# Fused cross-attention and FFN: value products in sets of 4, 3, 3 and 4, with loads, stores and FFN tiles in other slots

## The diff under test

The seven products of a pair lay in four slots, in parts of 4, 4, 2 and 4 tiles; they now lie in the slots -4, -1, 0 and +3 of the pair in parts of 4, 3, 3 and 4 tiles (the first pair's first part and the last pair's last part are split over two slots). Their weights and sums are loaded in slots of their own. The two LoRA tiles go to slots 14 and 17 of a block, the four FFN tiles to slots 17 and 18, two in each, beside outputs; their stores are issued one slot later. The context pieces come one slot earlier, and five of the sixteen rounds that mix weights later. The last load of output weights is issued in the last slot ahead of a store, not behind it.

```diff
--- before.py
+++ after.py
@@ -42,8 +42,8 @@
 LEAD, FFN = 0, 1
 
 
-FFN_SUMS, FFN_PIECES, FFN_TURNS, LORA, DENSE = (5, 6), (7, 8, 11, 12), (9, 10, 13, 14), (15, 16), (17, 18, 19, 20)
-X_LOAD, LEAD_SUMS, LEAD_PIECES, LEAD_TURNS = 21, (22, 25), (21, 22, 25, 26), (25, 26, 29, 30)
+FFN_SUMS, FFN_PIECES, FFN_TURNS, LORA, DENSE = (5, 6), (7, 8, 11, 12), (9, 10, 13, 14), (14, 17), (17, 18)
+X_LOAD, LEAD_SUMS, LEAD_PIECES, LEAD_TURNS = 20, (22, 25), (20, 21, 24, 25), (25, 26, 29, 30)
 LEAD_CHUNKS = (0, 2, 1, 3)
 CONSTANTS, LORA_LOAD, LORA_PIECES = (6, 7, 8, 9, 10), 11, (13, 14)
 WARM_UP = 10
@@ -77,8 +77,8 @@
 def dense_at(n):
     b, s = divmod(n, H)
     if b == BLOCKS - 1:
-        return (b - 1, 0) if n == LAST else None
-    return (b - 1, DENSE.index(s)) if 0 < b < BLOCKS and s in DENSE else None
+        return (b - 1, (0,)) if n == LAST else None
+    return (b - 1, ((0, 1), (2, 3))[DENSE.index(s)]) if 0 < b < BLOCKS and s in DENSE else None
 
 
 def piece_at(n):
@@ -103,18 +103,24 @@
 SUM_SIDE = {6: (0, 0), 7: (0, 1), 5: (1, 1), 3: (1, 0)}
 WEIGHT_SIDE = {1: (0, 0), 2: (0, 2), 3: (1, 2)}
 MIXED_SIDE = {6: (1, 1), 7: (0, 1), 4: (1, 0), 5: (0, 0)}
-T_ROUNDS = [*range(33, 52, 2), *range(61, 72, 2)]
-S_ROUNDS = [H * b + s for b in (1, 2) for s in (22, 26)]
+T_ROUNDS = [*range(33, 52, 2), 61, 65, 69, 72, 77, 80]
+S_ROUNDS = [H * b + s for b in (1, 2) for s in LEAD_PIECES[1::2]]
 ROUNDS = sorted(T_ROUNDS + S_ROUNDS)
 
 
 def products_at(n):
 
     for u in range(FIRST_PAIR, PAIRS):
-        first = 2 * G * u - (3 if u % 4 == 0 else 5)
-        slots = (first, first + 1, 2 * G * u - 1, 2 * G * u)
+        at = 2 * G * u
+        slots = {at - 4: ((1, 0), (1, 1), (2, 0), (2, 1)), at - 1: ((6, 0), (6, 1), (7, 0)),
+                 at: ((7, 1), (4, 0), (4, 1)), at + 3: ((5, 0), (5, 1), (3, 0), (3, 1))}
+        if u == FIRST_PAIR:
+            slots[at - 3], slots[at - 2] = slots[at - 4][:2], slots[at - 4][2:]
+            del slots[at - 4]
+        if u == PAIRS - 1:
+            slots[at + 3], slots[at + 4] = slots[at + 3][:2], slots[at + 3][2:]
         if n in slots:
-            return u, ((1, 2), (6, 7), (4,), (5, 3))[slots.index(n)]
+            return u, slots[n]
     return None
 
 
@@ -165,10 +171,10 @@
     if lora_at(n):
         found += [("lora", *lora_at(n))]
     if dense_at(n):
-        found += [("dense", *dense_at(n))]
+        found += [("dense", dense_at(n)[0], t) for t in dense_at(n)[1]]
     if products_at(n):
         u, products = products_at(n)
-        found += [("w", u, p, t) for p in products for t in range(2)]
+        found += [("w", u, p, t) for p, t in products]
     return found
 
 
@@ -508,8 +514,6 @@
 
             def load_product(number):
 
-                if number >= len(PRODUCTS) * (PAIRS - FIRST_PAIR):
-                    return
                 u, p = FIRST_PAIR + number // len(PRODUCTS), PRODUCTS[number % len(PRODUCTS)]
                 if number < 2:
                     sp.wait_ge(vo_ps, NUMBER["v", 2 * FIRST_PAIR - 1, PB - 1] + 1)
@@ -543,18 +547,30 @@
                              ).then_inc(sums_in[at], 16)
 
             def product_loads(n):
+
+                u, i = n // (2 * G), n % (2 * G)
                 if n == 2 * G * FIRST_PAIR - 4:
                     load_product(0)
                     load_product(1)
-                if products_at(n):
-                    u, products = products_at(n)
-                    if products == (1, 2):
-                        load_sums(u, 6)
-                        load_sums(u, 7)
-                    for p in products:
-                        load_product(product_number(u, p) + 2)
-                        if p in (6, 7):
-                            load_sums(u, 5 if p == 6 else 3)
+                if FIRST_PAIR <= u + 1 < PAIRS:
+                    if i == (6 if u + 1 == FIRST_PAIR else 5):
+                        load_product(product_number(u + 1, 6))
+                        load_product(product_number(u + 1, 7))
+                    if i == (5 if u + 1 == FIRST_PAIR else 6):
+                        load_sums(u + 1, 6)
+                        load_sums(u + 1, 7)
+                    if i == 7:
+                        load_product(product_number(u + 1, 4))
+                if FIRST_PAIR <= u < PAIRS:
+                    if i == 1:
+                        load_product(product_number(u, 5))
+                        load_product(product_number(u, 3))
+                    if i == 2:
+                        load_sums(u, 5)
+                        load_sums(u, 3)
+                    if i == 3 and u + 1 < PAIRS:
+                        load_product(product_number(u + 1, 1))
+                        load_product(product_number(u + 1, 2))
 
             def store(b, t):
                 emptied(sp, ("dense", b, t))
@@ -598,14 +614,18 @@
                     bias(n // 2 + 1)
                 if n > 0:
                     raw_pair(n + 1)
+                product_loads(n)
+                if n == LAST:
+                    pair_back(SLOTS)
                 at = piece_at(n)
                 if n == LORA_LOAD:
                     piece(2)
                     piece(3)
                 elif at and not (at[1] == "context" and b > 0):
                     piece(at[0] + 2)
-                if dense_at(n):
-                    store(*dense_at(n))
+                if dense_at(n - 1):
+                    for t in dense_at(n - 1)[1]:
+                        store(dense_at(n - 1)[0], t)
                 if s == X_LOAD and b < BLOCKS - 1:
                     if b == 0:
                         sp.wait_ge(wv_lo, C)
@@ -624,9 +644,7 @@
                         mix_saved(r)
                         piece(8 * (i // 2 + 1) + 6 + 2 * (i % 2))
                         piece(8 * (i // 2 + 1) + 7 + 2 * (i % 2))
-                product_loads(n)
-            pair_back(SLOTS)
-            for t in range(1, PB):
+            for t in range(PB):
                 store(END - 1, t)
             for t in range(PB):
                 store(END, t)
@@ -719,9 +737,8 @@
             def products(n, k):
                 if products_at(n):
                     u, found = products_at(n)
-                    for p in found[k:k + 1]:
-                        for t in range(2):
-                            product(u, p, t)
+                    for p, t in found[2 * k:2 * k + 2]:
+                        product(u, p, t)
 
             def output(g, t):
                 job = ("o", g, t)
@@ -815,7 +832,8 @@
                 if lora_at(n):
                     lora_inner(*lora_at(n))
                 if dense_at(n):
-                    dense(*dense_at(n))
+                    for t in dense_at(n)[1]:
+                        dense(dense_at(n)[0], t)
                 products(n, 0)
                 scores(n)
                 products(n, 1)
@@ -944,10 +962,10 @@
 
             def products(n):
 
-                if products_at(n) and products_at(n)[1][0] == 1:
-                    u = products_at(n)[0]
-                    g, half = 2 * u + 1, 1
-                    for t in range(2):
+                u, found = products_at(n) or (None, ())
+                g, half = (2 * u + 1, 1) if found else (0, 0)
+                for p, t in found:
+                    if p == 1:
                         act.wait_ge(v_lo, V_READ[g, half])
                         act.wait_ge(vo_ps, NUMBER["w", u, 1, t] + 1)
                         act.activation(values_f[:, v_block(g, half), t, :], bank_of(("w", u, 1, t))[:, :],
@@ -1136,21 +1154,19 @@
                     return
                 u, found = products_at(n)
                 fourth, second, third, top = (2 * u + 1, 1), (2 * u + 1, 0), (2 * u, 1), (2 * u, 0)
-                for p in found[k:k + 1]:
+                for p, t in found[2 * k:2 * k + 2]:
                     steps, after = {1: ((), None), 2: (((fourth, top),), 1), 6: (((fourth, second),), 1),
                                     7: (((second, fourth),), 6), 4: (((fourth, third),), 7),
                                     5: (((fourth, fourth), (second, second)), 4), 3: (((second, second),), 5)}[p]
-                    for t in range(2):
-                        if steps:
-                            dve.wait_ge(vo_ps, NUMBER["w", u, p, t] + 1)
-                            emptied(dve, ("w", u, after, t))
+                    if steps:
+                        dve.wait_ge(vo_ps, NUMBER["w", u, p, t] + 1)
+                        emptied(dve, ("w", u, after, t))
                         for of, to in steps:
                             if p in (2, 6, 4):
                                 dve.wait_ge(v_lo, V_READ[to])
                             last = dve.tensor_tensor(values_f[:, v_block(*to), t, :], bank_of(("w", u, p, t))[:, :],
                                                      values_f[:, v_block(*of), t, :], ALU.add)
-                        if steps:
-                            last.then_inc(vo_free, 1)
+                        last.then_inc(vo_free, 1)
 
```

## The program it belongs to

```python
h = layernorm(x)                                   # x: 32 x 64 x 512
q, k, v = h @ Wq, ctx @ Wk, ctx @ Wv               # 32 heads of 128
score = q k^T / sqrt(128) + position_bias          # per batch and head, 64 x 64
prob = softmax(where(mask, score, -inf))           # rows without a kept key: 0
x = x + tanh(g_xattn) * ((prob @ v) @ Wo)
y = layernorm(x) @ W^T + bias + lora(layernorm(x)) # a LoRA adapter for each batch
x = x + tanh(g_ffn) * y
```

## Baseline

| | before |
|---|---|
| time, median of 3 runs | 1775.94 us (1772.73 to 1780.38) |
| profiled execution: its time, its span | 1779.24 us, 1777.4 us |
| TensorE matmuls busy | 1720.8 us, 97% |
| VectorE busy | 1223.7 us, 69% |
| GpSimd busy | 898.0 us, 51% |
| ScalarE busy | 692.3 us, 39% |
| DMA | 407.95 MB, mean 230 GB/s |
| chain that ended last | PE 80%, DVE 7%, issue 4%, DMA 4%, POOL 3%, ACT 2% |

### One profiled run, no edit

One profiled execution on the slowest core, in us unless ns is written; L12 is line 12 of the kernel. 1 busy time (PEld: TensorE's weight loads), 2 busy tenths in 40 slices (PEclk: granted clock), 3 DMA queues, 4 the chain that ended last, 5 costly groups with the idle time before them and its releaser, 6 DMA issues.

```text
span 1777.4 us, 25712 instructions
## 1 busy us (share of the span) xinstructions
PE 1720.8 (97%) x8538; PEld 1449.8 (82%) x8538; DVE 1223.7 (69%) x2633; ACT 692.3 (39%) x1473; POOL 898.0 (51%) x1187
## 2 busy tenths in 40 slices
PE   8999999999999999999999999999899999999998
PEld 6788888888888888888778877888788888788777
DVE  5677677777676655676767777567676777677674
ACT  5555555544344443433333333233323333332331
POOL 5767777764566545554555543344433434333431
PEclk9999999999999999999999999999999999999999
DMA  7777878676677766657877685566675647565341
GB/s 272 271 265 250 287 245 294 252 252 228 224 234 237 247 213 201 237 198 274 305 259 256 223 296 196 180 232 222 226 273 205 222 174 284 196 245 205 113 141 44
DMA packets 162854, 407.95 MB, mean 230 GB/s; under 512 B 15553, under 2 KB 56641, under 8 KB 162722
## 3 DMA queue, kind: packets, MB, share of 16 engines
q1 hardware_dynamic: 162578, 406.04, 65.0%
q10 hardware_dynamic: 144, 0.26, 0.1%
HBM read 313.97 MB, written 92.27 MB: 229 GB/s over the span
## 4 chain that ended last, share of the span: by engine, by line
PE 80%; DVE 7%; issue 4%; DMA 4%; POOL 3%; ACT 2%; SPq 1%; DVEq 0%; ACTq 0%; POOLq 0%
PE vo_bank L372 12%; PE vo_bank L373 12%; PE vo_bank L374 12%; PE q_bank L372 6%; PE q_bank L374 5%; PE q_bank L373 5%; PE k_bank L373 5%; PE k_bank L372 5%; PE k_bank L374 5%; PE pv_two L377 4%; PE s_two L377 4%; DMA wv<-wv_mixed 2%; DVE score L1185 2%; PE pv_two L378 1%; PE s_two L378 1%
## 5 line engine op out<-in xcount | busy, mean ns | idle before, releaser
L1460 POOL TENSOR_TENSOR score<-score,row_max 128x256 f32<-128x256 f32 x128 | 78.6, 614 | 599.5 <-DVE row_max L1190 599.5
L1371 POOL TENSOR_TENSOR ot_lo<-attn,ot_hi 128x512 fp32r<-128x512 f32 x128 | 165.7, 1295 | 188.2 <-ACT ot_hi L881 188.2
L977 ACT ACTIVATE attn<-pv_two 128x512 f32<-128x512 f32 x128 | 76.5, 598 | 442.9 <-PE pv_two L378 442.9
L372 PE MATMUL q_bank<-xt_hi,wq 128*128 128x512 f32 x512 | 209.3, 409 | 0.0
L374 PE MATMUL q_bank<-xt_hi,wq 128*128 128x512 f32 x512 | 201.2, 393 | 0.0
L373 PE MATMUL q_bank<-xt_lo,wq 128*128 128x512 f32 x512 | 200.8, 392 | 0.0
L372 PE MATMUL k_bank<-ct_hi,wk 128*128 128x512 f32 x512 | 199.4, 389 | 0.8 <-DVE ct_lo L1101 0.8
L374 PE MATMUL k_bank<-ct_hi,wk 128*128 128x512 f32 x512 | 199.2, 389 | 0.0
L373 PE MATMUL k_bank<-ct_lo,wk 128*128 128x512 f32 x512 | 199.2, 389 | 0.0
L372 PE MATMUL vo_bank<-wo,ot_hi 128*128 128x512 f32 x496 | 193.0, 389 | 0.6 <-issue 0.6
L374 PE MATMUL vo_bank<-wo,ot_lo 128*128 128x512 f32 x496 | 193.0, 389 | 0.0
(11 more groups left out here) (210 smaller groups left out, 4086.2 us busy)
## 6 DMA issues: line engine op xcount, KB each, us to landing
wq<-wq_split SPq DMA_DIRECT2D x96, 512.0 KB, 3.3
wk<-wk_split SPq DMA_DIRECT2D x96, 512.0 KB, 3.8
wo<-wo_split SPq DMA_DIRECT2D x96, 512.0 KB, 5.7
wv<-wv_mixed SPq DMA_DIRECT2D x32, 1024.0 KB, 8.2
wv<-wv_split SPq DMA_DIRECT2D x24, 1024.0 KB, 6.9
raw_bias<-in_pair_bias SPq DMA_DIRECT2D x64, 256.0 KB, 6.0
wq_split<-wq SPq DMA_DIRECT2D x32, 512.0 KB, 2.9
wk_split<-wk SPq DMA_DIRECT2D x32, 512.0 KB, 4.1
```

The lines of the kernel that those rows point to most:

```text
L372: pe.matmul(to, left[0], right[0], start=first, stop=False)
L977: act.activation(by(attn, PB), pv_two[:, :, 1, :], ACT.Copy).then_inc(ot_b, 1)
L1371: pool.tensor_tensor(to, src, f32(of), ALU.subtract).then_inc(done, 1)
L1460: pool.tensor_tensor(score[:, :, :], score[:, :, :], row_max[:, :].unsqueeze(2).to_broadcast([P, PB, S]), ALU.subtract).then_inc(shift_don ...
```

## Forecast, written ahead of the run

TensorE, busy 97% of the span, was taken as the bound; gains of 6.8 + 5 + 1.5 + 3 + 6 = 22 us, less 4 us for new waits, gave 18 us, 1758 us, 8 in 10 between 1746 and 1773.

## Measured

Faster: a run takes 1.6% less time than it did.

The changed kernel takes 1746.91 us (median of 4 runs, 1744.67 to 1748.99), against 1774.76 us of the kernel before in the runs beside it (median of 4, 1772.73 to 1780.38). The ratio is 0.9838 with a 95% interval of 0.9812 to 0.9864: 28 us less.

The account below looks back on a forecast made before the run.

Parts of the forecast that it names:

- TensorE bounds the kernel: Whole kernel: TensorE is busy 97% of the span with unchanged matmuls, so only idle time and clock lost after gaps can move.
- Clock, about 6 us to come back: Behind TensorE's gaps: 3.4 and 1.8 us lost in two stretches, plus smaller dips less new ones; about 6 us return.
- Waits for VectorE's value sums: From 840 us on: more TensorE work covers VectorE's chain of one slot, so 5 of 5.7 us go.
- Waits for product weights: From 840 us on: 22 loads are tight, without loads of sums beside them; 5 of 8.2 us stay, 3 us go.
- The danger that the prediction named: Loads of products 4, 1 and 2: 22 waits of 1.6 us make 35 us, 1783 us; slower by over 0.5%: 0.08.
- LoRA in slots beside outputs: From 840 us on: no product follows LoRA on the same two banks, so 6.8 us of gate waits go.
- slots with only one product: Slots with one product beside queries and keys were claimed gone, the ground for 5 of 5.7 us of value-sum waits going.
- The wait for the last output weights: Kernel's end: weights no longer queue behind a store waiting for VectorE, but heads are ready little earlier; 1.5 of 2.8 us go.
- 1.8 us of clock behind it: Behind the wait for output weights: granted clock was 0.89 over 16 us, 1.8 us lost, counted in the 6 us of clock.
- 4 us had been taken off for new waits: Whole kernel: 4 us were subtracted from the 22 us of gains for waits that the new order makes.

## Looking back

### Why the prediction was right in its direction and short in its size

The prediction was 1758 us, 18 us less than before; measured were 28 us less, 1746.91 us, at the low edge of its range of 1746 to 1773. That it came so near rests in part on luck: terms that were too small by 20 us stand against one that was 14 us too good. The main cause of the gain is the new places of the product tiles. With that part alone the kernel took 1754.7 us, 21 of the 28 us. Before, some slots held one product or nothing beside queries and keys and were over in 10 to 13 us, others held two. TensorE waited there, in the bare slots themselves and behind the short ones, for weights and for the other engines, and behind such gaps the clock fell. In their new places the same matmuls had 44.0 us of idle time over the whole span in place of 56.6 us, and their busy time fell from 1720.8 to 1707.7 us.

- TensorE bounds the kernel, so only its idle time and its clock can move: right. The spans of the two profiled executions differ by 32.3 us, 20.0 us of them idle time of TensorE and 12.3 us busy time of the same 8538 matmuls.
- Clock, about 6 us to come back: too small by half, 12 us. The step that failed was to price two stretches of the trace (3.4 and 1.8 us of lost work) and to put all the rest at less than one of them. Seven falls of the clock lay between 840 and 1750 us, 30.7 us at the half level and so 15.4 us of lost work; the changed kernel has one there, of 3.4 us. The mean granted clock of other executions says the same: 0.986 to 0.993 in 26 of the kernel before, 0.996 to 0.999 in four of the changed one. The Trainium skill, TensorE: Matmul & The Clock Gate, section "HAM oscillation — how this bites in real kernels", says that TensorE falls back to its slow clock when it waits for data between bursts of matmuls, and pays for it each time. The trace agrees: behind the wait of 3.6 us for weights the 512-column matmuls started 0.43 us apart, against 0.23 us at full clock. But falls also came behind two waits of 0.5 and 1.3 us in one slot that followed a short one.
- Waits for VectorE's value sums, 5 of 5.7 us to go, as VectorE's chain of a slot would have more TensorE work over it: wrong in its sign. Waits on `values` grew from 5.7 to 14.4 us. What the step left out is where a product stands against VectorE's own order of work. The new slots put products whose sums VectorE makes right behind slots with outputs (the last and the fourth of each eight), where VectorE comes to the full bank only after transposes, keys and probabilities. With those sums moved one step ahead in VectorE's order the waits were gone, and the changed kernel took 1733.5 us in place of 1746.9 us.
- Waits for product weights, 5 of 8.2 us to stay: none stayed. The new slots alone, with the loads issued as before, brought them to 3.0 us (and 1.7 us for query weights, not seen before); with the loads in slots of their own too the rest was gone. The changed kernel with the old rule of loads had 4.5 us of them and took 1750.3 us, about 3 us more by the medians, with intervals that overlap. The slowest landing fell from 11.4 to 9.5 us, the median from 7.8 to 6.9 us. The danger that the prediction named, weights that are late for products 4, 1 and 2, was not met.
- LoRA in slots beside outputs, 6.8 us of waits for its gate to go: the wait went, the time did not. With LoRA and FFN moved alone the kernel took 1776.2 us, 0.9999 of before (0.9985 to 1.0014): 7.1 us of other waits (weights 3.4, values 2.6, issue 1.1) stood in the place of 6.8 us. On top of the new product slots the move, with the smaller ones beside it, may be worth more: 1754.7 us with the new product slots alone, 1750.3 us with everything but the new rule of loads. These 4.4 us are a difference of medians whose intervals overlap; waits of 5.2 us for the gate are in the first of the two kernels and not in the second.
- The waits called issue (9.8 us from 840 us on) and those for `v_lo` (2.0 us) were in the trace of the kernel before, and no term was made of them. Of these 11.8 us, 8.8 us were in the four slots without any product or output, and the change fills such slots. Filling one of them alone gave 3.4 us (1772.0 us, ratio 0.9977, 0.9962 to 0.9993), though the wait of 2.7 us in the empty slot before it and the fall of the clock stayed. In the changed kernel 2.7 us are left, 1.7 us of them in slot 124, which holds a single product: slots with only one product are not all gone, as the prediction had it, since the last part of the last pair is split over two.
- The wait for the last output weights, 1.5 us to go, and 1.8 us of clock behind it: less than 1 us of idle time, and no clock. With their load put back behind the store the changed kernel took 1748.2 us, which is not to be told from 1746.9 us, and the wait was 1.8 us in place of one of 1.1 us for `ot_lo`, with no fall behind it. The 2.8 us of the profile before were the wait of a single execution; three executions of other kernels with the same end had 1.5 us and no fall.

So the terms were further off than the sum: the one on values was 14 us too good, those on clock (6), issue and `v_lo` (9) and weights (5) were 20 us too small, and 4 us had been taken off for new waits. About 3 us more of the traces' 32 us are in waits of 0.6 us and less and in the part before 840 us, which had no term.

What stays open: which gaps make the clock fall. The kernel with the new slots alone had about 27 us of waits after 840 us, in pieces of at most 1.9 us, and one fall; the kernel before had falls behind pieces as short as that. Nor does one wait bring its fall each time: in a slot with the same work and the same two waits (0.5 and 1.3 us) the clock fell in one execution and not in another. No run took falls away without changing the waits as well, so the 12 us of clock are shown to go with the slots, not with any one wait. Nor did a run separate the two sides of the new product slots, more even parts and other places against outputs: that the evenness does it is argued, with the one filled slot for it.

### What to carry to other kernels

Where one engine is busy 97% of the time, add up its idle time and the busy time of the same instructions at the lower clock over the whole stretch, and give every row of waits a term, those without a named cause too. A wait that is taken away alone may only make room for others: moving LoRA and FFN alone was worth nothing here, new places for the product tiles 21 us. When a tile changes its slot, check where the engine that empties its bank stands in its own order at that time; moving the emptying one step ahead was worth 13 us here.

### What the runs showed of the hardware that was not expected

The clock's fall is no matter of one long wait. It came behind single waits of 3.6 and 2.7 us, and also behind 0.5 and 1.3 us in one slot, while in the changed kernel fourteen waits of 0.6 to 1.3 us, each in a slot of its own between 912 and 1602 us, brought none. Nor is it sure: of twelve slots with the same two waits of 0.5 and 1.3 us, in three executions (the kernel before, that with LoRA and FFN moved, that with one empty slot filled), the clock fell in five, two of three, three of five and none of four. One load of output weights, at the same place of the program order, kept TensorE waiting 1.5 us in three executions and 2.8 us in a fourth: a single wait in a single profile is not a size to count on.
